# A conditioned block and an adapter on one core: loop written out, a maximum by two small matmuls, rounding moved to ScalarE, delta units spread over all slots

**Trace summary.** How to read it: one execution, slowest core, us unless ns; L and a number is a source line. 1 busy time by engine, 2 the same in 40 slices (tenths; PEclk the granted TensorE clock), 3 DMA queues, 4 the chain that set the end, 5 groups by cost and what they waited for, 6 DMA issues and landing times.

```text
span 1031.6 us, 14604 instructions
## 1 busy us (share of the span) xinstructions
PE 966.2 (94%) x5307; PEld 467.7 (45%) x5307; DVE 681.9 (66%) x1138; ACT 329.8 (32%) x599; POOL 51.3 (5%) x53
## 2 busy tenths in 40 slices
PE   1899999999999989999999899999999999987998
PEld 1555544444444444444444344444444444444454
DVE  1878758766785748766885658756876677428433
ACT  2797832312321222212322223222332222115222
POOL 1000000000000000000000000000000000004153
PEclk9999999999999999999999999999999999989999
DMA  7442341545145412454145412544154512232365
GB/s 275 142 151 88 121 144 62 183 144 163 42 153 152 153 66 85 161 162 145 42 165 164 150 45 92 173 155 133 51 173 155 166 69 82 72 112 82 142 227 182
DMA packets 73314, 134.70 MB, mean 131 GB/s; under 512 B 5268, under 2 KB 10904, under 8 KB 72728
## 3 DMA queue, kind: packets, MB, share of 16 engines
q1 hardware_dynamic: 73240, 133.72, 39.5%
HBM read 112.72 MB, written 20.97 MB: 130 GB/s over the span
## 4 chain that ended last, share of the span: by engine, by line
PE 74%; DVE 15%; issue 6%; ACT 2%; SPq 2%; DMA 1%; DVEq 0%; POOL 0%; ACTq 0%; POOLq 0%
PE bank L892 16%; PE bank L893 16%; PE bank L894 16%; PE bank L950 10%; DVE natT L681 8%; PE bank L905 6%; PE bank L1063 2%; PE bank L1048 2%; DVE h L739 2%; DVE h L660 2%; PE bank L877 1%; PE bank L867 1%; ACT g L516 1%; PE bank L1039 1%; DVE h L833 1%
## 5 line engine op out<-in xcount | busy, mean ns | idle before, releaser
L892 PE MATMUL bank<-x_split,w_hi 128*128 128x512 f16 x1024 | 390.4, 381 | 10.0 <-issue 7.4
L893 PE MATMUL bank<-x_split,w_hi 128*128 128x512 f16 x1024 | 390.0, 381 | 0.0
L894 PE MATMUL bank<-x_split,w_lo 128*128 128x512 f16 x1024 | 389.8, 381 | 0.0
L681 DVE STREAM_TRANSPOSE natT<-nat 128x512 f32<-128x512 f32 x256 | 249.6, 1087 | 1.2 <-PE bank L905 0.8
L516 ACT ACTIVATE g<-h 128x512 f32<-128x512 f32 x128 | 80.6, 630 | 362.3 <-DVE h L739 362.3
L739 DVE SCALAR_TENSOR_TENSOR h<-bank,desc,g 128x512 f32<-128x512 f32 x128 | 94.8, 740 | 106.0 <-issue 66.3
L892 PEld LDWEIGHTS bank<-x_split,w_hi 128*128 128x128 f16 x1024 | 100.7, 98 | 129.9 <-issue 17.3
L894 PEld LDWEIGHTS bank<-x_split,w_lo 128*128 128x128 f16 x1024 | 100.7, 98 | 122.2 <-issue 2.5
L507 ACT ACTIVATE g<-bank,desc 128x512 f32<-128x512 f32 x128 | 87.3, 682 | 208.6 <-PE bank L894 208.6
L893 PEld LDWEIGHTS bank<-x_split,w_hi 128*128 128x128 f16 x1024 | 100.7, 98 | 115.1 <-issue 1.9
L751 DVE TENSOR_TENSOR absrun<-absrun,g 128x512 f32<-128x512 f32 x120 | 83.0, 691 | 75.1 <-ACT g L516 75.1
(11 more groups left out here) (118 smaller groups left out, 543.7 us busy)
## 6 DMA issues: line engine op xcount, KB each, us to landing
nat<-in_L_cond_Wdd SPq DMA_DIRECT2D x64, 512.0 KB, 3.6
nat<-in_L_cond_Wdu SPq DMA_DIRECT2D x64, 512.0 KB, 3.5
qreg<-in_L_cond_up_w SPq DMA_DIRECT2D x32, 256.0 KB, 4.3
xr<-in_x SPq DMA_DIRECT2D x32, 256.0 KB, 4.6
x_scratch<-xr SPq DMA_DIRECT2D x32, 256.0 KB, 4.8
xn<-in_x SPq DMA_DIRECT2D x7, 1024.0 KB, 6.4
out_y<-w_hi SPq DMA_DIRECT2D x7, 1024.0 KB, 4.3
h<-in_L_cond_down_w SPq DMA_DIRECT2D x4, 1024.0 KB, 7.6
```

The lines of the kernel that those rows point to most:

```text
L681: last = dve.transpose(natT[:, t, kk, :, :].rearrange("p a (r e) -> p e a r", e=4), nat[:, t, kk, :])
L892: pe.matmul(bank[:, :], w_hi[:, k, cols], xh[:, par, k, :], start=(k == 0), stop=False)
L893: pe.matmul(bank[:, :], w_hi[:, k, cols], xl[:, par, k, :], start=False, stop=False)
L894: mm = pe.matmul(bank[:, :], w_lo[:, k, cols], xh[:, par, k, :], start=False, stop=(k == KD - 1))
```

**Starting point.**

- time, median of 3 (lowest, highest): 1034.6 us (1031.19, 1034.74)
- profiled execution: time, its span: 1033.38 us, 1031.6 us
- TensorE, VectorE, ScalarE, GpSimd busy: 966.2, 681.9, 329.8, 51.3 us
- granted clock of TensorE, mean: 0.993
- first product of the first slot (L892): at 32.43 us
- one of L892, L893 and L894 starts every: 0.22 us
- one delta batch on TensorE, 32 matmuls (L905): 1.93 us
- VectorE, one: scaling L660, h L739, maximum L751: 680, 740, 691 ns
- VectorE, rounding L663; ScalarE, gelu L507, absolute value L516: 417; 682, 630 ns

**Task.**

```python
# x (4, 1024, 512), cond (4, 128), all float32
# L0
scale = cond @ norm_w.T + 1.0
ms = jnp.mean(x * x, axis=-1, keepdims=True)
h = x * (scale[:, None, :] * jax.lax.rsqrt(ms + EPS))
u = h @ up_w.T                                   # up_w (4096, 512)
val, gate = jnp.split(u, 2, axis=-1)
h = val * jax.nn.gelu(gate, approximate=False)
hq = round(h * 127 / max|h|, per row), wq = ternary down_w / its scale
x = hq @ wq.T + x                                # down_w (512, 2048)
# L1
dWd = ((cond @ Wdd.T + bdd) * 0.1).reshape(4, 128, 512)   # Wdd (65536, 128)
dWu = ((cond @ Wdu.T + bdu) * 0.1).reshape(4, 512, 128)   # Wdu (65536, 128)
down = jax.nn.relu(jnp.einsum('bld,bnd->bln', x, Wd + dWd) + bd)
up = jnp.einsum('bln,bdn->bld', down, Wu + dWu) + bu
return x + up
```

**Change tried.** The loop over chunks becomes straight code. The maximum over all partitions, before by a reduction on GpSimd, becomes a matmul with the identity, a reduction of one row and a matmul that spreads the value. Rounding in the first eight slots goes from one VectorE operation to two of ScalarE. The delta units begin in slots 14 and 15 of the first chunk, take every slot of chunks 1 to 6 (one, in slots 9 to 12 two) and the first four slots of the last; a batch is multiplied in the slot after its last unit, after the gate tile. A unit waits in one of three buffers and is turned into one of five. The deltas are loaded back in slot 5 of the last chunk instead of slot 12, and turned in slots 10 to 13. In VectorE's order a slot's maximum comes in the slot after, and the units behind the scaling.

```diff
         absrun = sb("absrun", [P, CH], F32)
         s_bc = sb("s_bc", [P, CH], F32)
...
-        def units_at(c, last, j):
+        def units_at(c, j):
             if is_first(c):
-                return []
-            if last:
-                return [2 * (j - 8), 2 * (j - 8) + 1] if 8 <= j < 12 else []
-            return [j - 4] if 4 <= j < 8 else [2 * (j - 8) + 4, 2 * (j - 8) + 5] if j >= 8 else []
-
-        def batch_at(c, last, j):
-            return [u // 4 for u in units_at(c, last, j) if u % 4 == 3]
-
-        def batch_of(i, par, beta):
-            k = beta if par else LOOP_UNITS // 4 + beta
-            return 10 * i + k, k % 2, 5 * i + k // 2
-
-        def chunks(eng, run):
-            run(0, 0, 0, 0)
-            with eng.Fori(0, NCH // 2 - 1) as i:
-                run(2 * i + 1, 1, i + 1, i)
-                run(2 * i + 2, 0, i + 1, i)
-            run(NCH - 1, 1, None, NCH // 2 - 1)
+                return [2 * (j - 14), 2 * (j - 14) + 1] if j >= 14 else []
+            if c == NCH - 1:
+                return [UNITS - 4 + j] if j < 4 else []
+            u = 4 + 20 * (c - 1) + j + min(max(j - 9, 0), 4)
+            return [u, u + 1] if 9 <= j < 13 else [u]
+
+        def batch_at(c, j):
+            before = units_at(c, j - 1) if j > 0 else units_at(c - 1, FT - 1) if c > 0 else []
+            return [u // 4 for u in before if u % 4 == 3]
+
+        def chunks(run):
+            for c in range(NCH):
+                run(c, c % 2, (c + 1) // 2 if c + 1 < NCH else None)
 
...
+            def load_nat(u):
+                m, t = u // 4, u % 4
+                src = (Wdd, Wdu)[m % 2].rearrange("(a u p e) h -> u p a (e h)", a=2, p=P, e=4)[4 * (m // 2) + t]
+                if u >= NAT:
+                    sp.wait_ge(nat_turned, u - NAT + 1)
+                sp.dma_start(nat[:, u % NAT, :, :], src).then_inc(nat_in[u % NAT], 16)
...
+                        for u in range(NAT):
+                            load_nat(u)
+                    for u in units_at(c, j):
+                        if u + NAT < UNITS:
+                            load_nat(u + NAT)
...
+                    for m in batch_at(c, j):
+                        if m % 2 == 1:
+                            store_stage(m)
+                    if last and j == 5:
                         load_deltas()
...
                     norm_x(c + 1)
 
 
-            pool.wait_ge(setup_dve, 3)
...
+            def round_pair(c, k0):
+                for k in (k0, k0 + 1):
+                    act.wait_ge(h_scaled, FT * c + k + 1)
+                    act.activation(h[:, k, :], h[:, k, :], ACT.Copy, bias=ROUND).then_inc(round_added, 1)
+                for k in (k0, k0 + 1):
+                    act.wait_ge(round_added, FT * c + k + 1)
+                    act.activation(q[:, k, :], h[:, k, :], ACT.Copy, bias=-ROUND).then_inc(q_done, 1)
...
+                    if not first and j < 8:
+                        round_pair(c - 1, 2 * j)
                     act.wait_ge(h_done, n + 1)
...
+            w_hi_half(0)
             for k in range(KD):
                 x_hi(-1, 0, k)
-            w_hi_half(0)
             w_square(2)
             w_hi_half(1)
-            chunks(act, run)
...
                     dve.tensor_tensor(h[:, k, :], h[:, k, :], s_bc[:, :], ALU.mult).then_inc(h_scaled, 1)
-                for k in (k0, k0 + 1):
-                    dve.wait_ge(h_scaled, FT * c + k + 1)
...
+            def turn_nat(u):
+                t = u % NATT
+                dve.wait_ge(nat_in[u % NAT], 16 * (u // NAT + 1))
+                if u >= NATT:
+                    dve.wait_ge(delta_mm, (u - NATT) // 4 + 2)
                 for kk in range(2):
-                    last = dve.transpose(natT[:, t, kk, :, :].rearrange("p a (r e) -> p e a r", e=4), nat[:, t, kk, :])
+                    last = dve.transpose(natT[:, t, kk, :, :].rearrange("p a (r e) -> p e a r", e=4), nat[:, u % NAT, kk, :])
                 last.then_inc(nat_turned, 1)
+
+            def absolute_max(c, j):
+                n = FT * c + j
+                dve.wait_ge(abs_done, n + 1)
+                if j == 0:
+                    dve.tensor_copy(absrun[:, :], g[:, 0, :]).then_inc(max_done, 1)
+                else:
+                    dve.wait_ge(max_done, n)
+                    dve.tensor_tensor(absrun[:, :], absrun[:, :], g[:, j % 2, :], ALU.max).then_inc(max_done, 1)
...
+            def turn_units(c, j):
+                for u in units_at(c, j):
+                    turn_nat(u)
+
+            def run(c, par, b):
...
-
-                    for u in units_at(c, last, j):
-                        turn_nat(i, par, u)
-                    if last and j == 14:
-                        layer_of_batch(0)
-                    if last and j == 15:
-                        layer_of_batch(1)
-                        layer_of_batch(2)
-                    if not first:
-                        if j == 0:
-                            finish_max(c - 1)
-                        if j < 8:
-                            quantise(c - 1, 2 * j)
-                        if 10 <= j < 10 + TT:
-                            residual(c - 1, j - 10)
+                    if not first and j == 0:
+                        finish_max(c - 1)
+                        turn_units(c, j)
+                    if not first and j < 8:
+                        quantise(c - 1, 2 * j)
+                    if j > 0:
+                        absolute_max(c, j - 1)
+                    if not first and 10 <= j < 10 + TT:
+                        residual(c - 1, j - 10)
+                    if j > 0:
+                        turn_units(c, j)
+                    if last and 11 <= j < 15:
+                        layer_of_batch(j - 11)
                     if first and j + 2 < FT:
                         w_lo_half(j + 2)
                     if first and j == 2:
...
-                    dve.wait_ge(abs_done, n + 1)
-                    if j == 0:
-                        dve.tensor_copy(absrun[:, :], g[:, 0, :]).then_inc(max_done, 1)
-                    else:
-                        dve.wait_ge(max_done, n)
-                        dve.tensor_tensor(absrun[:, :], absrun[:, :], g[:, j % 2, :], ALU.max).then_inc(max_done, 1)
+                    if j == FT - 1:
+                        absolute_max(c, j)
...
@@ -765,8 +768,6 @@
                             scales_of_batch(c, b)
                         for k in turn_in(c, j):
                             x_lo(c, 1 - par, k)
-                    if last and j == 15:
-                        layer_of_batch(3)
...
-            dve.wait_ge(setup_pool, 1)
-            dve.tensor_scalar(allmax[:, :], allmax[:, :], 2.0 ** -100, 2.0 ** 126, ALU.max, ALU.min).then_inc(setup_dve, 1)
+            dve.wait_ge(max_turned, 1)
+            dve.tensor_reduce(max_row[:, :], VAL[1][0:1, 0:P], AX.X, ALU.max).then_inc(max_found, 1)
+            dve.wait_ge(max_found, 1)
+            dve.tensor_scalar(max_diag[:, :], identf[0:1, 0:1], max_row[:, 0:1], None, ALU.mult).then_inc(max_found, 1)
+            dve.wait_ge(x_rstd, 1)
+            for t in range(TT):
+                dve.tensor_scalar(xn[:, t, :], xn[:, t, :], rstd[:, t:t + 1], None, ALU.mult).then_inc(x_scaled, 1)
+            w_exponents(0)
+            w_scale(0)
+            dve.wait_ge(max_spread, 1)
+            dve.tensor_scalar(allmax[:, :], VAL[1][:, P:P + 1], 2.0 ** -100, 2.0 ** 126, ALU.max, ALU.min).then_inc(setup_dve, 1)
...
-            dve.wait_ge(x_rstd, 1)
-            for t in range(TT):
-                dve.tensor_scalar(xn[:, t, :], xn[:, t, :], rstd[:, t:t + 1], None, ALU.mult).then_inc(x_scaled, 1)
-            w_exponents(0)
-            w_scale(0)
             dve.wait_ge(setup_dve, 9)
             dve.tensor_copy(sc_now[:, :], sc[:, :, 0]).then_inc(sc_copied, 1)
+            w_lo_half(0)
             for k in range(KD):
                 x_lo(-1, 0, k)
-            w_lo_half(0)
...
                     if jj == 1:
-                        pe.wait_ge(setup_dve, 1)
+                        pe.wait_ge(setup_dve, 4)
...
-            def up_products(par, ft, bank, done):
+            def up_products(par, ft, bank, done, x_waits=False):
                 cols = slice(ft * P, (ft + 1) * P)
                 for k in range(KD):
+                    if x_waits:
+                        pe.wait_ge(ta_freed, k + 1)
                     pe.matmul(bank[:, :], w_hi[:, k, cols], xh[:, par, k, :], start=(k == 0), stop=False)
                     pe.matmul(bank[:, :], w_hi[:, k, cols], xl[:, par, k, :], start=False, stop=False)
                     mm = pe.matmul(bank[:, :], w_lo[:, k, cols], xh[:, par, k, :], start=False, stop=(k == KD - 1))
                 mm.then_inc(done, 1)
 
-            def delta_products(i, par, beta):
-                m, kind, g = batch_of(i, par, beta)
+            def delta_products(m):
                 pe.wait_ge(nat_turned, 4 * m + 4)
-                if kind == 0:
```

(95 more changed lines are left out.)

37 lines of the change are left out of this document (5 added, 32 removed).

**Outcome.** The kernel now needs 4.0% less time.

| | before | after |
|---|---|---|
| time, median (lowest, highest) | 1033.94 us (1031.19, 1034.74) | 992.64 us (991.73, 993.82) |
| ratio, 95% interval | | 0.9604 (0.9586 to 0.9623) |
| span of the profiled execution | 1031.6 us | 989.6 us |
| TensorE, VectorE, ScalarE busy | 966.2, 681.9, 329.8 us | 962.7, 649.3, 444.4 us |
| first product | 32.43 us | 18.23 us |

The account below looks back on a forecast made before the run. The prediction took TensorE, busy 966 of 1031.6 us, to bound the kernel and summed the pauses removed: 1034.6 - 15 - 8 - 6 - 13 + 1 = 993.6 us. It predicted 993 us, between 982 and 1009.

Parts of the forecast that it names:

- The pauses at the delta products: TensorE's 18.1 us of waits for transposed delta units: units lie one slot earlier, VectorE keeps up, 15 us taken back.
- The loop: Where the loop goes round: two pauses of 7.4 us with clock dips behind them; written out, 8 us gained.
- The deltas coming back: Last chunk: deltas return before they are needed, 4.3 us of waiting and about 1.5 us of half-clock matmuls; 6 us gained.
- The start: Before the first product: maximum on TensorE frees the pow, first products at about 19 us instead of 32.4; 13 us gained.
- The rounding on ScalarE: Each chunk's start: chain longer by about 1.5 us, mostly inside the slack of two banks; 1 us lost.
- The way to a slower kernel: Whole kernel: six chunk-start stops of 3.7 us, late pow, delta pauses kept, only 5 us gained; 1044 us, chance of slower 0.03.

**Why the total was right and the terms were not.**

The kernel went from 1033.9 to 992.6 us, and the forecast was 993 us. The main cause is that TensorE, which bounds the kernel, no longer stands still in chunks 1 to 7: 30.8 us of pauses there (18.1 for transposed delta units, 7.4 at the turn of the loop, 5.3 for the deltas coming back) became 0.5, and this stretch became 38.1 us shorter, from 798.4 to 760.3. A second cause is the start, where the first product comes 14.2 us earlier; the first chunk gives 9.5 us back, and the part behind chunk 7 another 0.8. The forecast had 28 us for chunks 1 to 7, 13 for the start and nothing for the loss in the first chunk: 41 in all. That the total was right to 1 us is luck, two errors of about 10 us that cancel.

**The pauses at the delta products: right in kind, 3 us too small, and argued in part from the wrong part of the change.** The forecast took 15 of 18.1 us back, as the batches would come a slot after their last unit and VectorE would keep up, "because the 417 ns roundings leave it". The pauses went entirely. The distance of a slot is one reason, but the roundings are none: with the rounding put back on VectorE the kernel took 992.62 us, the same. And the forecast did not name the later maximum, which turned out to be worth as much as the distance. What matters is when a transpose is done against when TensorE wants it. VectorE's timeline of the kernel before, from one h to the next in the first eight slots of a chunk (begin, duration, instruction, idle time before it):

```profile
163.44 0.75 DVE L739 SCALAR_TENSOR_TENSOR h<-bank,desc,g 128x512 f32<-128x512 f32 x1
164.89 0.69 DVE L751 TENSOR_TENSOR absrun<-absrun,g 128x512 f32<-128x512 f32 x1 [0.69 <-ACT g L516]
165.50 2.02 DVE L681 STREAM_TRANSPOSE natT<-nat 128x512 f32<-128x512 f32 x2
167.36 1.27 DVE L660 TENSOR_TENSOR h<-h,s_bc 128x512 f32<-128x512 f32 x2
168.55 0.76 DVE L663 TENSOR_SCALAR qreg<-h 128x512 bf16<-128x512 f32 x2
169.22 0.75 DVE L739 SCALAR_TENSOR_TENSOR h<-bank,desc,g 128x512 f32<-128x512 f32 x1
```

From one h to the next are 5.78 us, and 0.69 of them VectorE waits for ScalarE's absolute value of the h it has just made; over the kernel that wait was 75.1 us. It is no work and stands in no sum of busy times, such as the 4.97 us that the forecast gave VectorE's work in a slot. The same slots in the kernel after:

```profile
173.13 0.68 DVE L746 SCALAR_TENSOR_TENSOR h<-bank,desc,g 128x512 f32<-128x512 f32 x1
173.74 1.26 DVE L659 TENSOR_TENSOR h<-h,s_bc 128x512 f32<-128x512 f32 x2
174.92 0.68 DVE L687 TENSOR_TENSOR absrun<-absrun,g 128x512 f32<-128x512 f32 x1
175.52 2.12 DVE L677 STREAM_TRANSPOSE delta_reg<-delta_reg 128x512 f32<-128x512 f32 x2
177.67 0.75 DVE L746 SCALAR_TENSOR_TENSOR h<-bank,desc,g 128x512 f32<-128x512 f32 x1
```

4.54 us, with the scaling between h and the maximum, so that the absolute value is ready; over the kernel that wait fell from 75.1 to 27.4 us. The Trainium skill, TensorE: Matmul & The Clock Gate, section Architectural detail, says that the queues of ScalarE and VectorE are strictly first in, first out; the rows of the kernel before agree: the transposes, which waited for no load in that whole trace, stand behind the maximum. With the delta batches put back into the slot of their last unit, the pauses of chunks 1 to 7 were 4.5 us; with the maximum alone put back behind its h, 3.4 us; with both put back 23.2 us, and the kernel at 1028.0 us although the units were still spread evenly and the rounding was on ScalarE. The later maximum and the later batch each take nearly all of the pauses away, the spread alone does not. Whether the two would do it without the spread wasn't tried.

**The loop: right in kind, 3 us too small.** Forecast were 8 us for the loop over chunks 1 to 6 written out; the kernel before with that alone took 1022.6 us beside 1033.6, 11 us less. Two pauses, together 7.4 us, went, and with them two stretches of 3.4 us at half the clock, which held 6.5 us of matmuls and so cost 3.2.

**The deltas coming back: 6 us forecast.** They are loaded in slot 5 of the last chunk instead of slot 12. TensorE's wait of 4.3 us for them and one of 1.0 us for the weights built from them are gone, and so is the stretch of 6.8 us at half the clock behind it, with 5.1 us of matmuls in it, 2.5 us. By the two traces that is 7.8 us; no run isolates it.

**The start: the size was right, its cause half seen.** The first product was forecast at about 19 us, 13 us earlier, and came at 18.23, 14.2 us earlier. With the maximum over the partitions put back as a reduction on GpSimd, ahead of the pow of the norm, the kernel took 1005.4 us, so the matmuls in its place are worth 12.8 us. The forecast said that the pow was held behind the reduction, and it was. With the reduction behind the pow instead, the reduction was held for 9.65 us though its input was there, and the kernel took 997.9 us: it is the switch between the two that costs, in either order, and taking the reduction off GpSimd is what avoids it.

**The first chunk: a term that the sum did not have.** The forecast had the batches and the units' places, but did not ask what the units do where they begin. In slot 14 of the first chunk, where the delta units now begin, VectorE waits 4.87 us for the first unit's load, issued in the same slot, and puts two units ahead of h; TensorE then pauses 5.5 us at the down pieces and 1.0 at the chunk's end, 5.9 more than before, and runs 3.4 and 6.8 us at half the clock, with 3.4 and 4.2 us of matmuls in them, 3.8 us more. That is 9.7 us of the 9.5 measured. With the units loaded four slots earlier the kernel took 988.9 us, 3.7 us less. Its first chunk is still 5.3 us longer than before, with 3.4 us more of pauses and one stretch of 3.4 us at half the clock: two units in a slot still hold h back.

**The rounding on ScalarE: no cost.** The forecast added 1 us, as the rounding on ScalarE would lengthen the chain of steps that begins a chunk. With the rounding on either engine chunks 1 to 7 took 760.3 us.

**The way to a slower kernel** rested on straight code stopping TensorE at every chunk, on the pow waiting as long as before and on VectorE keeping the pauses at the delta products. With the loop alone written out no pause at a chunk's start was in the trace, the pow ran at 9.3 us, and the pauses went.

**What to carry to other kernels.**

Read the timeline of an engine that runs beside the bottleneck for waits between its own instructions: an operation that needs another engine's answer to the operation just before it belongs a step later in the order, behind work that is ready, and this gained more here than moving work off the engine. Give the bottleneck's consumers a step of distance as well; here either slack was nearly enough, and with both taken away the kernel was 25 to 32 us slower than with one. And where a schedule is spread over more slots, look at its first slot by itself, for there its loads have had no lead.

**What the runs showed of the hardware.**

- GpSimd took about 10 to 12 us to go from one kind of operation to another. The pow behind the partition reduction started 11.66 us after it in the kernel before, 10.89 in that with the loop alone written out and 10.71 in the kernel after with the reduction put back ahead of the pow; the reduction behind the pow started 9.65 us after it. Each had its input long there, and nothing in the profile names the time. Without the reduction ahead of it the pow began at 9.32 us with its input there at 9.16. Behind the fills of buffers at the very start the reduction began 7.14 to 8.81 us after them, 1.5 to 3.3 us after its input. The Trainium skill, GPSIMD Engine Reference, section 2.1 Instruction dispatch, says that the first call of GpSimd code that has just been loaded pays a load of about 6 us which no instruction in a profile shows. The traces agree in that no instruction fills the time; here it was 9.65 to 11.66 us, and it came on the way back to an ordinary operation too. Whether it is that load they do not show.
- A pause costs TensorE more than its idle time. In chunks 1 to 7 the pauses explain 30.3 us of the 38.1, and half the clock, with 11.5 us of matmuls in its three stretches, 5.8. The remaining 2.0 us are not accounted for. A part may be that a matmul of 512 columns lasts 381 ns where the next starts after 215, so that a pause ends an overlap of about 0.17 us that counts as busy; as an estimate that is up to 3.7 us for 22 pauses, more than is left. One of the three stretches, behind the loop's first turn (stretch, length, busy time of TensorE, its weight loads, VectorE, ScalarE and GpSimd, granted clock, DMA share, GB/s):

```profile
365.00:368.40 3.40, 3.40 (x10) 1.23 (x9) 0.00 (x0) 0.00 (x0) 0.00 (x0) 0.50 0.58 224
```

- The granted clock differs from run to run for the same code. Four executions of the kernel with the maximum and the batches both put back had a mean of 0.983 three times and 0.995 once, and took 1027.6 to 1030.2 us and 1019.3. The kernel before showed no half clock (1.2 GHz) in its first chunk, the kernel with only the loop written out, whose start is the same, 6.8 us of it, and its first chunk took 108.0 us instead of 106.0. The falls named in this document came in or right behind pauses of TensorE, of 4.09 and 3.28 us at the loop's turn, 5.5 at the down pieces, 4.34 at the deltas and 3.0 to 3.1 at delta batches, or behind the start, where it had been busy for 9.9 of 18.2 us.
